# VectorE's order in attention, the causal mask, and the loads at attention's end

## What was changed

VectorE's v additions are split: the first two run ahead of the normalise of block u-3, the last two behind it, and the normalise no longer follows its statistics directly where the next step makes v. The x sums move from behind the residual to ahead of the row maximum. The mask is added by VectorE to the scores in PSUM instead of by a matmul with an identity. TensorE's waits for the x sums and the earlier v additions stand ahead of the q projection. At attention's end the first weights are summed by VectorE, the loads of the second and third pair of weights are issued behind the loop, their sums on GpSimd follow the last normalise factors, y's transposes come two to a step in the last four steps, and a second group of y sums moves from GpSimd to VectorE. The order of the first gate/up iterations follows.

```diff
-ITS = ([(0, 0), (1, 0), (2, 0), (0, 1), (1, 1), (2, 1), (0, 2), ...
+ITS = ([(0, 0), (0, 1), (1, 0), (1, 1), (2, 0), (2, 1), (0, 2), ...
 # TensorE, project_v
-            if n == 0:
-                e.wait_ge(dve_bs, 1)
-            e.wait_ge(dve_xs, n + 1)
             if u >= LAG + 1:
                 e.wait_ge(dve_res, u - LAG)
-            if n > 0:
-                e.wait_ge(dve_v, V_DVE * n)
 # TensorE, scores
-                    if c == g and dc == 0:
-                        e.matmul(PS[:, c * 512 + j * P:c * 512 + (j + 1) * P], identb[:], maskb[:],
-                                 start=False, stop=False)
 # TensorE, ahead of the first project_q of a step
+                if u in PAIR_STEP:
+                    n = PAIR_STEP.index(u)
+                    if n == 0:
+                        e.wait_ge(dve_bs, 1)
+                    else:
+                        e.wait_ge(dve_v, V_DVE * n)
+                    e.wait_ge(dve_xs, n + 1)
 # VectorE
         for u in range(NU):
             if u in PAIR_STEP:
-                v_pair(PAIR_STEP.index(u))
+                n = PAIR_STEP.index(u)
+                v_first(n)
+                if u >= LAG + 1:
+                    normalise(u - LAG - 1)
+                v_last(n)
+                if n + 2 < NU // 2:
+                    x_sums(n + 2)
             e.wait_ge(pe_sc, u + 1)
...
+            diag = PS[:, (u % NT) * P:(u % NT + 1) * P]
+            e.tensor_tensor(diag, diag, maskb[:], ALU.add).then_inc(dve_mask, 1)
+            e.wait_ge(dve_mask, u + 1)
             e.reduce_max(...)
             if u >= LAG:
                 attended(u - LAG)
-            if u in PAIR_STEP and PAIR_STEP.index(u) + 2 < NU // 2:
-                x_sums(PAIR_STEP.index(u) + 2)
-            if u >= NU - 5:
-                y_sum(0, u - (NU - 5))
-        for u in range(NU - LAG, NU):
-            attended(u)
+                if u + 1 not in PAIR_STEP:
+                    normalise(u - LAG)
+            if u == NU - 5:
+                y_sum(0, 0)
+                y_sum(0, 1)
+            if u == NU - 4:
+                for op in (2, 3, 4):
+                    y_sum(0, op)
+            if u == NU - 3:
+                for op in (0, 1, 2):
+                    w_sum(0, op)
+            if u == NU - 2:
+                w_sum(0, 3)
+                w_sum(0, 4)
+            if u == NU - 1:
+                for op in (0, 1, 2):
+                    y_sum(1, op)
+        attended(NU - 2)
+        normalise(NU - 2)
+        y_sum(1, 3)
+        y_sum(1, 4)
+        attended(NU - 1)
+        normalise(NU - 1)
 # GpSimd
-            if u == NU - 3:
-                load_w(1)
             if u >= LAG:
                 attended(u - LAG)
-            if u == NU - 1:
-                load_w(2)
-            if u >= NU - 3:
-                for hp, op in (((0, 0), (0, 1), (0, 2)), ((0, 3), (0, 4), (1, 0), (1, 1)),
-                               ((1, 2), (1, 3), (1, 4)))[u - (NU - 3)]:
-                    w_sum(hp, op)
-        attended(NU - 2)
-        e.wait_ge(pe_sc, NU)
-        w_sum(2, 0)
-        w_sum(2, 1)
-        attended(NU - 1)
-        w_sum(2, 2)
-        w_sum(2, 3)
-        w_sum(2, 4)
-        for tp in range(1, NTP):
-            y_sums(tp)
+        load_w(1)
+        for u in range(NU - LAG, NU):
+            attended(u)
+        e.wait_ge(pe_att, NU)
+        load_w(2)
+        for hp in (1, 2):
+            for op in range(5):
+                w_sum(hp, op)
+        y_sums(2)
+        y_sums(3)
 # SyncE
+        def y_pieces(u):
+            return (u - LEAD, u - LEAD + 1) if u < NU - 4 else (2 * u - LEAD - NU + 4, 2 * u - LEAD - NU + 6)
             if u >= LEAD:
-                y_piece(u - LEAD)
+                for r in range(*y_pieces(u)):
+                    y_piece(r)
```

More of the change, by code:

```diff
@@ L36 @@
 NBLK = NU // 2
-ITS = ([(0, 0), (1, 0), (2, 0), (0, 1), (1, 1), (2, 1), (0, 2), (0, 3), (1, 2), (1, 3), (2, 2), (2, 3)]
+ITS = ([(0, 0), (0, 1), (1, 0), (1, 1), (2, 0), (2, 1), (0, 2), (0, 3), (1, 2), (1, 3), (2, 2), (2, 3)]
        + [(hp, tp) for hp in range(3, NHP) for tp in range(NTP)])
@@ L96, in bank @@
         return PS[:, k * 512:k * 512 + width]
-    identb = at("identb", 0, [P, P], BF16)
     maskb = at("maskb", 256, [P, P], BF16)
@@ L200, in build_program @@
     dve_wp = sem("dve_wp")
+    dve_mask = sem("dve_mask")
     dve_nmax = sem("dve_nmax")
@@ L313, in scores @@
             e.wait_ge(act_proj, q_index(u // 4, ND - 1) + 1)
-            if u == 0:
-                e.wait_ge(pool_const, 2)
-            else:
+            if u > 0:
                 e.wait_ge(act_exp, u)
@@ L377, in w_ready @@
             def w_ready(n):
-                if tp == 0 and hp < 3:
-                    e.wait_ge(pool_w, 5 * hp + n)
+                if tp == 0 and hp in (1, 2):
+                    e.wait_ge(pool_w, 5 * (hp - 1) + n)
                 elif tp == 0:
-                    e.wait_ge(dve_w, 5 * (hp - 3) + n)
+                    e.wait_ge(dve_w, 5 * max(hp - 2, 0) + n)
             if tp == 0:
@@ L385, in gate_up @@
             if hp == 0:
-                if tp == 0:
-                    e.wait_ge(dve_yc, 1)
+                if tp < 2:
+                    e.wait_ge(dve_yc, tp + 1)
                 else:
-                    e.wait_ge(pool_yc, tp)
+                    e.wait_ge(pool_yc, tp - 1)
             if it == 0:
@@ L571, in row_stats, with aggregate_row @@
             return e.bn_stats(stats[:, sl, h, :], r[:, h * 512:(h + 1) * 512])
-        def normalise(r, L):
+        def aggregate_row(L):
             sl = L % 2
@@ L578, in normalise @@
             e.bn_aggr(mv[:, sl, :], stats[:, sl, :, :].rearrange("p a c -> p (a c)")).then_inc(dve_mv, 1)
-            e.wait_ge(pool_rstd, L + 1)
+        def normalise(u):
+            r, sl = xr[u % NXR], u % 2
+            e.wait_ge(pool_rstd, u + 1)
             e.tensor_scalar(r[:], r[:], mv[:, sl, 0:1], rstd[:, sl:sl + 1],
@@ L596, in attended @@
             row_stats(r, u % 2, 1).then_inc(dve_st, 1)
-            normalise(r, u)
+            aggregate_row(u)
         def y_sum(tp, op):
@@ L611, in y_sum, with v_first @@
                 e.tensor_tensor(b[:, 0:4, :], b[:, 0:4, :], b[:, 4:8, :], ALU.subtract).then_inc(dve_yc, 1)
-        def v_pair(n):
+        def v_first(n):
             T = VT[n % 2]
-            p, q, r = bank(6), bank(7), bank(5)
+            q, r = bank(7), bank(5)
             e.wait_ge(pe_v, V_MM * n + 2)
@@ L621, in v_pair, with v_last @@
             e.tensor_tensor(T[:], r, T[:], ALU.add).then_inc(dve_v, 1)
+        def v_last(n):
+            T = VT[n % 2]
+            p, q = bank(6), bank(7)
             e.wait_ge(pe_v, V_MM * n + 6)
@@ L651, in dve_program, with w_sum @@
         x_sums(1)
+        def w_sum(hp, op):
+            b = w_buf(hp)
+            a11, a12 = WA[b][:, :, 0:4, :], WA[b][:, :, 4:8, :]
+            a21, a22 = WB[b][:, :, 0:4, :], WB[b][:, :, 4:8, :]
+            if op == 0:
+                e.wait_ge(w_in[b], w_loads(hp))
+                e.tensor_tensor(WS[b][0][:], a11, a22, ALU.add).then_inc(dve_w, 1)
+            elif op == 1:
+                e.tensor_tensor(WS[b][2][:], a11, a12, ALU.add).then_inc(dve_w, 1)
+            elif op == 2:
+                e.tensor_tensor(WS[b][1][:], a21, a22, ALU.add).then_inc(dve_w, 1)
+            elif op == 3:
+                e.tensor_tensor(a12, a22, a12, ALU.subtract).then_inc(dve_w, 1)
+            else:
+                e.tensor_tensor(a21, a11, a21, ALU.subtract).then_inc(dve_w, 1)
         for u in range(NU):
             if u in PAIR_STEP:
-                v_pair(PAIR_STEP.index(u))
+                n = PAIR_STEP.index(u)
[5 more added lines that the diff above has]
+                    x_sums(n + 2)
             e.wait_ge(pe_sc, u + 1)
@@ L657, in dve_program @@
                 e.wait_ge(act_exp, u - 3)
+            if u == 0:
+                e.wait_ge(pool_const, 2)
+            diag = PS[:, (u % NT) * P:(u % NT + 1) * P]
+            e.tensor_tensor(diag, diag, maskb[:], ALU.add).then_inc(dve_mask, 1)
+            e.wait_ge(dve_mask, u + 1)
             e.reduce_max(nmax[:, u % 4:u % 4 + 1], PS[:, 0:(u % NT + 1) * P], axis=AX.X,
@@ L715, in gate_up @@
             e.tensor_tensor(h[:, 2:4, 1, :], two(Tu[k][:]), two(ur), ALU.mult).then_inc(dve_g, 1)
[L717 to L731, removed]
         def wd_sums(n):
@@ L890, in pool_program @@
         e.memset(epsb[:], EPS)
-        e.memset(identb[:], 0.0)
         e.memset(maskb[:], 0.0).then_inc(pool_const, 1)
         e.wait_ge(pool_const, 1)
-        e.affine_select(out=identb[:], in_=identb[:], compare_op=ALU.not_equal, fill=1.0, base=0,
-                        pattern=[[-1, P]], channel_multiplier=1)
         e.affine_select(out=maskb[:], in_=maskb[:], compare_op=ALU.is_ge, fill=-1e30, base=0,
@@ L986, in sp_program @@
             if u >= LEAD:
-                y_piece(u - LEAD)
+                for r in range(*y_pieces(u)):
+                    y_piece(r)
```

(2 more changed lines are left out.)

## The program it belongs to

```python
q, k, v = x @ Wq, x @ Wk, x @ Wv                  # x: 16 x 2048 x 1024
scores = where(causal_mask, -inf, q @ k.T) / 32
x = layernorm(x + softmax(scores) @ v @ Wo)
gate, up = x @ wg.T, x @ wu.T                     # hidden 3072
x = layernorm(x + (silu(gate) * up) @ wd.T)
```

## The kernel as it stood

| what | value |
|---|---|
| time, median of 3 runs | 1456.95 us (1455.23 to 1461.61) |
| time of the profiled execution | 1452.56 us |
| span of its slowest core (core 2) | 1450.7 us |
| spans of the other cores | 1428.5 (core 5) to 1448.5 us (core 7) |
| mean granted TensorE clock, core 2 / core 5 | 0.988 / 0.998 of full speed |
| TensorE / VectorE / ScalarE / GpSimd busy | 95% / 62% / 24% / 13% of the span |
| attention on core 2 | from about 69 to 564 us |
| mask matmuls (L324), 32 | 7.0 us busy |
| x sums (L636 to L640), 80 | 0.42 us each |
| normalise (L580), 32 | 0.81 us each, 49.2 us of waiting for GpSimd ahead of them |

### Profiler output for the unedited kernel

One profiled execution on the slowest core, in us unless ns is written; L12 is line 12 of the kernel. 1 busy time (PEld: TensorE's weight loads), 2 busy tenths in 40 slices (PEclk: granted clock), 3 DMA queues, 4 the chain that ended last, 5 costly groups with the idle time before them and its releaser, 6 DMA issues.

```text
span 1450.7 us, 19992 instructions; the slowest of 8 cores (1428.5 to 1450.7 us)
## 1 busy us (share of the span) xinstructions
PE 1378.8 (95%) x6336; PEld 627.5 (43%) x6464; DVE 892.6 (62%) x1444; ACT 346.2 (24%) x563; POOL 185.6 (13%) x224
## 2 busy tenths in 40 slices
PE   7999999998999948999999999999999999999998
PEld 2444444444434423444444444444444444444443
DVE  1236454445644524666777787778777777777776
ACT  1132222212222101222222222222222221111111
POOL 5001101001100127970000000000000000000000
PEclk9999999999999979999999999999999999999999
DMA  9936734357563799713425535553353955555552
GB/s 147 168 81 144 162 100 96 99 118 180 138 130 83 115 126 191 163 44 73 88 84 129 133 108 133 127 134 108 80 160 102 311 212 203 203 204 202 204 204 87
DMA packets 144324, 202.11 MB, mean 139 GB/s; under 512 B 74976, under 2 KB 110304, under 8 KB 141152
## 3 DMA queue, kind: packets, MB, share of 16 engines
q1 hardware_dynamic: 126944, 145.77, 34.4%
q0 software_dynamic: 17280, 55.06, 21.6%
HBM read 141.03 MB, written 78.12 MB: 151 GB/s over the span
## 4 chain that ended last, share of the span: by engine, by line
PE 84%; DVE 6%; DMA 4%; issue 3%; POOL 2%; DVEq 0%; ACT 0%; POOLq 0%; SPq 0%; ACTq 0%
PE PS L373 40%; PE PS L445 19%; PE PS L321 6%; PE PS L345 6%; PE PS L269 6%; PE PS L284 4%; PE PS L252 3%; DMA ET<-E 2%; DVE stats L571 2%; DVE xr L592 2%; DMA wk<-wkt 1%; DMA wb<-wgu 1%; POOL rstd L905 1%; DVE vt L618 1%; DMA ybf<-xr 0%
## 5 line engine op out<-in xcount | busy, mean ns | idle before, releaser
L345 PE MATMUL PS<-v,ET 128*128 128x512 bf16 x532 | 122.0, 382 | 21.1 <-DMA ET<-E 20.0
L321 PE MATMUL PS<-xT,qT 128*128 128x512 bf16 (+3 forms) x631 | 124.1, 347 | 0.4
L269 PE MATMUL PS<-xT,A 128*128 128x512 bf16 x498 | 118.9, 384 | 2.6 <-DVE B L567 1.1
L373 PE MATMUL PS<-ra,ws 128*128 128x512 bf16 x376 | 99.0, 384 | 5.9 <-DVE tmp L682 5.5
L373 PE MATMUL PS<-rb,ws 128*128 128x512 bf16 x376 | 98.4, 382 | 0.4
L373 PE MATMUL PS<-ra,wb 128*128 128x512 bf16 x378 | 97.7, 379 | 0.4
L373 PE MATMUL PS<-ys,wa 128*128 128x512 bf16 x376 | 97.5, 379 | 0.4
L373 PE MATMUL PS<-ys,wb 128*128 128x512 bf16 x376 | 97.5, 379 | 0.4
L373 PE MATMUL PS<-rb,wa 128*128 128x512 bf16 x376 | 97.5, 379 | 0.4
L592 DVE SCALAR_TENSOR_TENSOR xr<-PS,ri,xr 128x1024 f32<-128x1024 f32 x32 | 41.1, 1284 | 81.4 <-PE PS L345 80.0
L373 PE MATMUL PS<-ys,ws 128*128 128x512 bf16 x376 | 90.0, 379 | 0.4
(11 more groups left out here) (139 smaller groups left out, 1976.0 us busy)
## 6 DMA issues: line engine op xcount, KB each, us to landing
hdram<-hst SPq DMA_DIRECT2D x48, 512.0 KB, 3.2
hb<-hdram SPq DMA_DIRECT2D x16, 1536.0 KB, 9.1
xr<-x SPq DMA_DIRECT2D x32, 512.0 KB, 3.8
ydram<-xr SPq DMA_DIRECT2D x32, 512.0 KB, 2.8
xd<-ydram SPq DMA_DIRECT2D x32, 512.0 KB, 9.0
out<-xd SPq DMA_DIRECT2D x31, 512.0 KB, 3.0
wdx<-wst POOLq DMA_DIRECT2D x12, 896.0 KB, 4.2
xT<-xt POOLq DMA_DIRECT2D x8, 1024.0 KB, 28.4
```

Of the source, the lines that this page charges most:

```text
L269: mm = e.matmul(bank(q_bank(n)), A[:, dc, m * P:(m + 1) * P], xT[G % NXT][:, dc, :], start=dc == 0, stop=dc == ND - 1)
L321: mm = e.matmul(bank(c, w), q[:, dc, j * P:(j + 1) * P], xT[(4 * s + c) % NXT][:, dc, 0:w], start=dc == 0, stop=dc == ND - 1)
L345: mm = e.matmul(bank(b0 + h), ET[u % NE][:, k, :], V[(s * NT + k) % NV][:, h * 512:(h + 1) * 512], start=k == 0, stop=k == t)
L373: mm = e.matmul(out, w[:, dc, :], y[:, dc, :], start=start and dc == 0, stop=dc == 3, skip_group_check=not start)
```

## Forecast, written ahead of the run

TensorE was taken to bound the kernel, so its standstills count. Core 5's 1428.5 us, less 13, 4 and 2, plus 1, gave 1410.5; some 5 for remaining transpose wait and 4 for the median run gave 1419 us, range 1408 to 1438.

## On the chip

New time over old: 0.9722, so faster.

The changed kernel takes 1416.6 and 1417.2 us; its ratio to the kernel before is 0.9722, with a 95% interval of 0.9682 to 0.9762. Two further runs of it (1483.4 and 1523.9 us), in which the cores of one die were granted a lower TensorE clock than the others, are left out of the comparison, so the plain median of the four (1450.3 us) is not used here. The profiled execution took 1416.58 us; its slowest core is core 7, and all cores now lie between 1405.1 and 1414.7 us, where before they lay between 1428.5 and 1450.7.

The account below looks back on a forecast made before the run.

Parts of the forecast that it names:

- The transposes: End of attention: TensorE's long wait for transposed probabilities, priced at the 22 us between slowest core and core 5.
- A lone pair: End of attention: one pair of weight loads lands in some 12 us, so the transpose lands about when TensorE asks.
- step 29: Attention step where the long wait was placed: transpose issued at 494.67 us, TensorE going on at 530.05 us.
- v's first addition: Attention, VectorE: running it ahead of the normalise and its GpSimd trip saves 13 of 14.1 us of TensorE waits.
- The mask: Attention scores: mask matmuls leaving TensorE give perhaps 2 of their 7.0 us, being pipelined.
- mask and x sums in front of the row maximum: Attention, VectorE: about 2.4 us of work, expected hidden except in short rows, counted as 1 us of cost.
- The x sums: Attention, VectorE: moved ahead of the row maximum; counted only within the 1 us cost shared with the mask.
- Gate/up's start: First gate/up rows: GpSimd scales the last rows before summing weights, saving 4 of 5.5 us of TensorE's wait.
- The sum for an undisturbed core: Whole kernel, starting from core 5's span: 1428.5 - 13 - 4 - 2 + 1 = 1410.5 us.
- a rest of the transposes' wait: Slowest core, attention: some 5 us of the wait for transposes remain and are added to the sum.
- the median run: Whole kernel: the median run lies 4 us above the profiled one, added to the sum.
- The way to the other side: End of attention: y transposes queue behind the load, VectorE waits, TensorE stands over 20 us; about 1465 us; slower 0.03.

## Review

### Why the prediction was right, and which of its terms were off

The forecast was 1419 us, range 1408 to 1438; the changed kernel takes 1416.6 to 1417.2.

**The main cause of the outcome** is that TensorE stands still far less in attention, above all for two reasons. The larger on the slowest cores: a second load of gate/up weights was in flight together with the transposes of the probabilities. With this load alone put back, TensorE waits 11.2 to 24.8 us on every core (0 to 7.0 in the changed kernel) and the kernel takes 1431.1 us, ratio 0.984 to the kernel before in place of 0.972. The other, on all cores alike: the normalise with its trip over GpSimd stood in front of v's first addition. With this order alone put back, 14 waits of 12.0 us return, attention is 14.3 us longer and the kernel takes 1427.8 us. Of some 40 us that the change saved, the first is thus worth 14 and the second 11 us of the kernel's time. The x sums, put back alone, cost 4 us of attention; the time is 1424.0 us, with an interval that overlaps the changed kernel's. The third load of weights, the y transposes two to a step, the sums moved between VectorE and GpSimd and the new order of the first gate/up iterations were not undone one by one; what each of them is worth is not shown.

**The transposes.** The prediction took the 22 us between the slowest core and core 5 for the price of this wait, to vanish with the second load but for 5 us. The runs agree: 7.0 us were left on core 2. A lone pair was to land in some 12 us; on core 7 its two transfers landed after 9.9 and 13.6 us, where with the second pair put back the medians over both pairs are 19.4 and 24.4 (core 5). It named step 29 for the wait; the transpose was issued in step 28 and TensorE waited in step 30, at block 28's product with v. The sum is not touched by that. Part of the price was not waiting: in the run with the load put back, the 26 matmuls behind the 24.84 us of waiting took 7.54 us, where the changed kernel's same 26 took 5.77. The granted clock was 0.70 in the stretch of the wait and 0.72 in the next, between the two levels of 1.2 and 2.4 GHz, after TensorE had stood still; it is 1.00 in the changed kernel at that place.

**v's first addition.** For moving this addition ahead of the normalise 13 us were counted; with the old order put back alone attention is 14.3 us longer. The wait that the profile lists understates the loss: after it, the last matmul in front of the wait no longer overlaps with the next, some 0.16 us each time (four matmuls take 1.03 us to their end, but the next group starts 0.86 us after them).

**The mask.** 2 us were counted as a gain. TensorE does save about that, 32 times 0.05 to 0.06 us between the starts of a mask matmul and the next, but with the mask put back on TensorE attention is 0.7 to 1.0 us shorter and the kernel takes 1414.3 us, within the noise the same. The step that failed is that mask and x sums in front of the row maximum would cost 1 us, in short rows: the mask alone costs some 2.2 us of waits, 1.8 of them there. The Trainium skill gives, in "TensorE: Matmul & The Clock Gate", section "Wait — 56ns, not 53.3ns?", 55.6 ns from start to start for 128 columns at the higher clock; the 0.05 to 0.06 us of this trace agree, and the 219 ns that the profile lists as one mask matmul's time is not what it costs.

**The x sums.** The prediction saw in their move only a small cost. With them alone behind the statistics again, attention is 4 us longer: they delay the residual of the next step in short rows, 2.7 us of it, and v's addition in two neighbouring steps, 1.0. The 2.7 us were not in the sum. Against the kernel before, the moves of mask and x sums about cancel there: TensorE waits 4.1 to 4.4 us for residuals ahead of v's products in it, 3.7 to 3.9 in the changed kernel, 1.9 or 2.0 with the mask back on TensorE and 6.4 or 6.6 with the x sums put back.

**Gate/up's start.** 4 of 5.5 us of TensorE's wait for VectorE's first addition there were counted. Core 2 gives 5.3 (5.5 to 0.2 us), but two cores had only 0.2 us before the change, and over all eight the mean went from 3.3 to 1.8 us. On core 5, whose span the sum starts from, it fell from 3.8 to 1.3: the term was too large, 2.5 us and not 4. On core 7 it fell from 3.8 to 2.3 us, and a new wait of 5.2 us came: the y transposes, now beside the moved loads, held SyncE's queue and with it the stores of h. Behind it the granted clock was 0.60 from 580 to 585 us, and four matmuls took 1.86 us instead of 1.03. This is only read from the trace; no run tested it.

**The sum for an undisturbed core**, one that hardly waits for transposes as core 5 before, was 1410.5 us; core 5 came to 1405.7. Its attention is 19.7 us shorter. The rows give 14.0 of waits and 2.3 of overlap for v, 1.6 for transposes (3.4 to 1.8), 1.7 for the mask matmuls, 0.4 for shorter waits for residuals (4.1 to 3.7), and minus 1.8 for the new wait before one block's scores: 18.2. The other 1.5 us fit the two waits that moved ahead of the q projection: from the first q matmul of a v step to the first product it is 1.95 us before and 1.84 after, 0.11 us in each of 16 steps, 1.8 in all. That was argued from two timelines, not tested alone.

**The total is partly luck.** In it, 5 us for a rest of the transposes' wait and 4 for the median run are added to 1410.5. The undisturbed core came out 4.8 us lower. The slowest core lies 9.0 us above it and not 5, and it is core 7, where TensorE waited behind the stores of h and only 0.9 us for transposes; core 2, with 7.0 us of waits for transposes, lies 8.4 us above it. The step from the profiled core to the median time is about 2 us and not 4. These misses cancel to within about 2 us; the two large terms, the second load and v's first addition, were right by themselves.

**The way to the other side**, by which VectorE would wait for y and weights ahead of a row maximum and the kernel take 1465 us, shows on a small scale at most: block 28's maximum stands behind two y sums (2.4 us of work on core 7, with no wait for y listed), and TensorE waited 1.8 us for the exponentials before the next scores.

### What to carry to other kernels

Look first at what differs between cores that run the same program: the core with 3.4 us of one wait told the price of the 20 us on another. Then look on every core before a wait becomes a term: gate/up's first one was 5.5 us on one core and 0.2 on two others. Loads that nobody needs soon belong behind the last transfer that an engine is waiting for, and moving them moves the collision too, so see what stands there. In an in-order queue, put the operation that the bounding engine waits for ahead of one that makes a round trip over another engine, and take the busy time of short pipelined matmuls for what their neighbours' starts say, not for their listed duration.

### What the runs showed of the hardware

- Transposes beside two pairs of weight loads (int32 in memory, bf16 on the core) land late, and the DMA engines together move less: with two pairs of loads in flight the 16 engines moved 95 GB/s at a listed share of 1.18, with one pair, which had landed by then, 228 GB/s at 1.06. The slowest transpose of probabilities at attention's end landed after 13.9 to 16.5 us on the eight cores with one pair, and after 27.2 to 38.4 with two. The runs show that the second pair's presence does it; which part of the engines gives way, and whether the change of type matters, is not shown. The Trainium skill says in "DMA: Bandwidth & Descriptors", section "Queues, rings and completion order", that each engine takes turns between its queues packet by packet; no run here shows single turns, and turns alone do not say why all engines together move less.
- A wait that TensorE meets costs more than its listed idle time, 14.3 us for 12.0 in 14 waits.
- The same wait can cost granted clock on one core and not on another: with the x sums put back, TensorE waited 2.50 us at the same place on cores 0, 1 and 4; in the four us behind it the clock was 0.57 on core 0 and 1.00 on cores 1 and 4.
